# Another time table for the last three layers of a four-layer network, and a convolution on 128 rows, on one core

## The chip, the core and the metric

The kernel runs on one core of a Trainium2 chip. The time is the device time of one launch in microseconds (us). Engines: PE (TensorE, matmuls), DVE (VectorE), ACT (ScalarE), POOL (GpSimd), SP (SyncE, which here only issues transfers).

## What is computed

The input x is (128, 32, 512) in f32: 4096 rows of 512. Four layers run one after another, each as x = x + ffn(cond(x)). Cut to what matters:

```python
# layer 0
c = conv1d(x, weight, pad=4, taps=9, groups=4) + ctx[:, :, None] + bias
x = x + gelu(c @ inter_w + inter_b) @ output_w + output_b          # 512 -> 2048 -> 512
# layers 1, 2, 3: cond mixes the 32 channels of a batch with a matrix of its own
c = einsum('boi,bih->boh', agg_w, x) + agg_b[:, :, None]
# layer 1: octonion products with ternary weights, 512 -> 1360 -> 512
x = x + oct(silu(oct(c, w_gate)) * oct(c, w_up), w_down)
# layer 2: a dense product, a router over 15 logits (top 8) and a low-rank product
x = x + c @ base_W.T + base_b + lora(c, softmax(c @ router_W.T + router_b))
# layer 3: quantised
xs = bf16(c) * inv_gate; scale = max|xs| / 127; q = round(xs / scale)   # the same with inv_up
inter = clip(silu(gemm(q_gate, w_gate)) * gemm(q_up, w_up), -10, 10)
x = x + gemm(quant(bf16(inter) * inv_inter), w_down)                # 512 -> 256 -> 512
```

## The kernel before

The 4096 rows are 32 tiles of 128 rows (4 batches of 32 channels), taken in 8 groups of 4 tiles (GT = 4). To keep the precision of f32, every operand of a large product is held as a high and a low f16 part, and a product is three matmuls: high by high, low by high, high by low (lines 1401 to 1403; two at lines 1586 and 1597, where the weight is ternary and needs no low part). In general ACT or DVE makes the high part and POOL the low part, by a subtraction (hidden_low, condT_low, y_low, x_low).

**First half: layer 0, slots 0 to 127.** 16 slots make a group, and each does one of the 16 chunks of 128 hidden columns. The convolution of the next group's tiles stands between the chunks. For it the padded rows are written to memory as x_padded_high and x_padded_low and read back as x_shifted: SHIFTS = 3 copies, each moved by one column, stand above each other on 3 × 32 = 96 rows, high and low in tiles of their own. So one matmul covers three of the nine taps. For each of the 16 blocks of a tile (4 column chunks by 4 batches), 3 steps of two matmuls add up: x_shifted_high by high and low weights (64 columns) and x_shifted_low by the high weights (32 columns). Into free slots go fillers that prepare the later layers' weights (PREP_AT: the sums for the ternary scales abs_sums and mean0, mean1, mean2, and their transpositions T0a to T2).

**Second half: layers 1 to 3, from slot 128.** A round has NS = 15 slots per group: 11 chunks of layer 1, the last of them of 80 columns, and 4 slots without a chunk. In a slot with a chunk, PE does the gate product (into hidden_bank, line 1586, condT by oct_gate), then steps of other tiles, then the up product (oct_up). ACT takes Silu of the gate product (into b_rows, line 799), DVE multiplies with up (hidden), ACT rounds to hidden_high (line 812) and POOL makes hidden_low (line 937). down1 is a tile's down product of layer 1 over all 11 chunks (oct_down, line 1597), and needs the last hidden_low.

All other work is put into slots by tables, one number for each tile of a group: MIX1_AT and MIX2_AT (the mixing of channels for layers 1 and 2), DOWN1_AT, SMALL_AT (router logits and the low-rank inner product), ROUTE_AT (the router's softmax, with an Exp on ACT, line 826), BASE_AT and LORA_AT (the layer 2 products), and COND3_AT, the slot in which layer 3 of a tile begins. A number above 14 lies in the next round, beside the next group's chunks. From COND3_AT on the quantised layer of one tile goes through these steps:

- y_split, one slot ahead: ACT makes y_high and POOL y_low (line 958) of the tile.
- +0: PE mixes (cond3, lines 1401 to 1403, y by mix), ACT writes the bf16 rows (cond_bf, line 768), and POOL multiplies with the two smoothing vectors (smooth, x_gate_up, line 926).
- +1: DVE finds the maxima and scales (scales), and ACT scales and rounds (round_in, q_gate_up, lines 773 to 776).
- +2: PE transposes (turn, line 1658), DVE copies qT out (line 1264), PE does gate_up (line 1667), ACT Silu, and POOL the product with up (line 947).
- +3: DVE and ACT quantise the inner rows (inter_scale, round_inter, q_inter).
- +4: PE transposes (turn_inter, line 1675) and multiplies (down3, line 1682), POOL adds to x (line 951 and after), and SP sends the tile out.

Within a slot the code of each engine fixes the order by hand. Each engine runs its own queue in program order and waits on semaphores, so an instruction that waits stops all that stand behind it. SP issues the transfers of the layers the same way, at fixed slots.

Of the kernel before, what the change touches and what calls it, by code (L numbers as in the profile page):

```python
# [27 lines left out]
SHIFTS = 3  # L28
# [86 lines left out]
def allocate(nc, hold):  # L115
# [3 lines left out]
    def sb(name, shape, dt):  # L119
# [28 lines left out]
    h.conv = both.take("conv_steps", [SHIFTS * C, TAPS // SHIFTS, 2, C], F16)  # L148
# [18 lines left out]
    h.x3 = [first.take(f"x_shifted_{s}", [SHIFTS * C, 2, JB, XW], F16) for s in ("high", "low")]  # L167
# [15 lines left out]
    h.tapin = a0.take("tapin", [C, TAPS, C], F32)  # L183
# [138 lines left out]
def layers(nc, a, h, out):  # L322

    with ExitStack() as ctx:
# [111 lines left out]
        def _(sp):  # L436
# [43 lines left out]
            def shift_tile(n, t):  # L480
                m = GT * n + t
                wait(sp, s_cmm, m - 1)
                for s in range(2):
                    v = h.xpad[s].rearrange("(m j c) d -> m c j d", j=JB, c=C)[m]
                    for k in range(SHIFTS):
                        sp.dma_start(x3[s][C * k:C * k + C, m % 2, :, 0:XW - k], v[:, :, k:XW]).then_inc(s_x3[m % 2], 16)
# [70 lines left out]
            for n in range(L0G):  # L557
# [19 lines left out]
                if n == 4:  # L577
                    down_rows(1)
                if n == 5:
                    down_rows(0)  # L580
                if n == 6:
# [37 lines left out]
            for slot in range(ROUNDS_END):  # L619
                g, s = divmod(slot, NS)  # L620
                for k, t in due_tiles(slot, [at + 4 for at in COND3_AT]):
# [3 lines left out]
                if s == 2 and 0 < g < GROUPS:  # L625
                    rows2(g)
                if s == 3 and g + 2 < GROUPS:
                    rows1(g + 2)
                if s == 5 and 0 < g <= GROUPS:
                    rows3(g - 1)  # L630
                if s == 9 and GT <= g + 2 < GROUPS:
# [5 lines left out]
        def _(act):  # L637
# [42 lines left out]
            def prep(slot):  # L680
# [30 lines left out]
                elif slot in (38, 56):  # L711
                    turned(slot // 50, 0, 6, f"T{slot // 50}a")
                elif slot in (40, 58):
                    turned(slot // 50, 6, HK, f"T{slot // 50}b")
                elif slot == 72:
# [54 lines left out]
            def round_in(w):  # L770
                act.wait_ge(s_rec, w + 1)
                for m in range(2):
# [15 lines left out]
            def second(slot):  # L788
# [12 lines left out]
                for k, t in due_tiles(slot, COND3_AT):  # L801
                    cond3_out(GT * k + t)
                for k, t in due_tiles(slot, [at + 1 for at in COND3_AT]):
                    round_in(GT * k + t)
                for k, t in due_tiles(slot, [at + 3 for at in COND3_AT]):
# [7 lines left out]
                for k, t in due_tiles(slot, [at + 2 for at in COND3_AT]):  # L813
                    silu_out(GT * k + t)
                for at, layer, k, t in MIXES:
                    if at == slot + 2:
                        split(MIX[layer, k, t], layer, k, t)
                for k, t in due_tiles(slot, [at - 1 for at in COND3_AT]):
# [4 lines left out]
                for k in (due(slot, ROUTE_AT + 1),):  # L823
                    if k is not None:
                        act.wait_ge(s_lmax, k + 1)
                        nc.scalar.activation(h.lexp[:, :, :], h.lexp[:, :, :], ACT.Exp).then_inc(s_lexp, 1)
                late(SECOND + slot)

            act.wait_ge(s_pre, 2)
            nc.scalar.copy(h.conv[:, :, 0, :], out_bank[2][0:SHIFTS * C, 0:TAPS // SHIFTS * C].rearrange(  # L830
# [38 lines left out]
            act.wait_ge(s_late, 16 * NLATE)  # L869
            act.wait_ge(s_stage, 16 * NSTAGE)  # L870
            for slot in range(ROUNDS_END):
                second(slot)

        @block.gpsimd
        def _(pool):
            nc.gpsimd.memset(h.ones[:, :], 1.0).then_inc(s_const, 1)
# [866 lines left out]
```

## Time and profile before

| | us |
|---|---|
| median of 3 runs (lowest to highest) | 1787.3 (1785.06 to 1787.66) |
| the profiled execution | 1787.2 |
| its span | 1785.4 |

| engine | busy us | share of the span |
|---|---|---|
| PE | 1567.0 | 88% |
| POOL | 738.7 | 41% |
| DVE | 652.0 | 37% |
| ACT | 530.5 | 30% |

The mean granted clock of TensorE over the span is 0.943 of the full one. The first half ends at 855.09 us, the first down1 of the second half starts at 923.14, and the later rounds' first down1 at 1006.57, 1113.15, 1218.51, 1322.59, 1427.34, 1532.78 and 1632.61. What follows is the end of the last group, without chunks. "Idle before" in a row is the time in which the engine stood still ahead of that instruction, with what released it.

### The profile page before, as it was taken

Reading aid. Unit: us, or ns where it says so; the run is one execution under the profiler, and the core shown is the slowest. Engines: PE = TensorE matmul, PEld = TensorE weight load, DVE = VectorE, ACT = ScalarE, POOL = GpSimd, SP = SyncE. Lnnn points to the kernel's source line nnn. Section 1 sums busy time; section 2 is a strip of 40 time slices with the busy share of each in tenths; the row PEclk is TensorE's granted clock in tenths of the full one; section 3 lists DMA queues with packets and bytes.
Section 4 is the critical chain, followed back from the end, with each engine's and each line's share of the span. In section 5 each row is a group of like instructions: output and inputs, shape, how many; then the busy total and the mean of one; then the engine's idle time right before and its main releaser. Section 6 shows DMA issues by size and latency. Waiting matters only on the chain.

```text
span 1785.4 us, 26210 instructions
## 1 busy us (share of the span) xinstructions
PE 1567.0 (88%) x10806; PEld 806.8 (45%) x10806; DVE 652.0 (37%) x1340; ACT 530.5 (30%) x880; POOL 738.7 (41%) x649
## 2 busy tenths in 40 slices
PE   3889998999999999999699889899888989998552
PEld 3445443544555454544345444454445445444321
DVE  2332113322424342111122354453535445354543
ACT  1223110311311111111233344453534435353422
POOL 1432323333233433334144456464655645454432
PEclk9989988999999999999899999899999989999865
DMA  9341403323040405060300011010101100010000
GB/s 244 101 113 56 108 24 94 73 69 96 25 118 18 139 20 155 19 181 1 95 1 17 1 27 38 7 29 30 35 30 27 38 7 22 7 27 6 20 6 23
DMA packets 116876, 95.86 MB, mean 54 GB/s; under 512 B 52096, under 2 KB 92656, under 8 KB 116759
## 3 DMA queue, kind: packets, MB, share of 16 engines
q1 hardware_dynamic: 109847, 91.23, 18.5%
q10 hardware_dynamic: 6912, 2.96, 0.7%
q8 instruction: 86, 1.41, 0.3%
q14 instruction: 31, 0.25, 0.0%
HBM read 65.83 MB, written 26.94 MB: 52 GB/s over the span
## 4 chain that ended last, share of the span: by engine, by line
PE 73%; POOL 9%; DMA 6%; DVE 4%; ACT 4%; SPq 2%; issue 2%; POOLq 0%; ACTq 0%; DVEq 0%
PE hidden_bank L1586 15%; PE outs_bank L1401 7%; PE outs_bank L1597 7%; PE outs_bank L1402 7%; PE outs_bank L1403 7%; PE hidden_bank L1401 5%; PE hidden_bank L1402 5%; PE hidden_bank L1403 5%; PE aux_bank L1434 3%; DMA x_padded_low<-x_low 2%; DMA x_shifted_low<-x_padded_low 2%; PE outs_bank L1667 2%; POOL x_gate_up L926 2%; POOL y_low L958 2%; POOL x_low L898 1%
## 5 line engine op out<-in xcount | busy, mean ns | idle before, releaser
L980 POOL TENSOR_TENSOR hidden_low<-hidden,hidden_high 128x512 f16<-128x512 f32 x128 | 159.9, 1249 | 517.9 <-DVE hidden_high L1378 517.9
L859 ACT ACTIVATE hidden<-hidden_bank,b 128x512 f32<-128x512 f32 x128 | 88.0, 688 | 608.7 <-PE hidden_bank L1403 607.8
L1401 PE MATMUL hidden_bank<-condT_high,w_high 128*128 128x512 f16 x512 | 200.3, 391 | 8.5 <-ACT hidden L859 5.1
L1402 PE MATMUL hidden_bank<-condT_low,w_high 128*128 128x512 f16 x512 | 200.1, 391 | 0.0
L937 POOL TENSOR_TENSOR hidden_low<-hidden,hidden_high 128x512 f16<-128x512 f32 (+1 forms) x88 | 104.0, 1181 | 231.6 <-ACT hidden_high L812 230.8
L1403 PE MATMUL hidden_bank<-condT_high,w_low 128*128 128x512 f16 x512 | 199.6, 390 | 0.0
L1401 PE MATMUL outs_bank<-w_high,hidden_high 128*128 128x512 f16 x512 | 194.3, 380 | 0.0
L1402 PE MATMUL outs_bank<-w_low,hidden_high 128*128 128x512 f16 x512 | 194.2, 379 | 0.0
L1403 PE MATMUL outs_bank<-w_high,hidden_low 128*128 128x512 f16 x512 | 194.0, 379 | 0.0
L1378 DVE CAST hidden_high<-hidden 128x512 f16<-128x512 f32 x128 | 62.3, 486 | 348.7 <-ACT hidden L859 348.7
L1586 PE MATMUL hidden_bank<-condT_high,oct_gate 128*128 128x512 f16 (+1 forms) x352 | 134.4, 382 | 16.9 <-ACT b_rows L799 15.9
L1597 PE MATMUL outs_bank<-oct_down,hidden_high 128*128 128x512 f16 (+1 forms) x352 | 140.3, 399 | 2.7 <-POOL hidden_low L937 2.7
L1597 PE MATMUL outs_bank<-oct_down,hidden_low 128*128 128x512 f16 (+1 forms) x352 | 139.2, 395 | 0.0
L1586 PE MATMUL hidden_bank<-condT_high,oct_up 128*128 128x512 f16 (+1 forms) x352 | 137.1, 389 | 0.0
L1586 PE MATMUL hidden_bank<-condT_low,oct_up 128*128 128x512 f16 (+1 forms) x352 | 136.7, 388 | 0.0
L1586 PE MATMUL hidden_bank<-condT_low,oct_gate 128*128 128x512 f16 (+1 forms) x352 | 134.4, 382 | 0.0
L1321 DVE SCALAR_TENSOR_TENSOR hidden<-hidden_bank,oct_scales,b_rows 128x512 f32<-128x512 f32 (+1 forms) x88 | 66.0, 750 | 143.0 <-PE hidden_bank L1586 118.2
L1434 PE MATMUL aux_bank<-conv_steps,x_shifted_high 96*128 96x64 f16 x1440 | 86.8, 192 | 26.3 <-DMA x_shifted_low<-x_padded_low 26.3
L1434 PEld LDWEIGHTS aux_bank<-conv_steps,x_shifted_high 96*128 96x128 f16 x1440 | 84.8, 100 | 32.1 <-issue 29.6
L915 POOL TENSOR_TENSOR x_low<-x,x_high 128x512 f16<-128x512 f32 x60 | 70.0, 1166 | 50.0 <-ACT x_high L753 50.0
L812 ACT CAST hidden_high<-hidden 128x512 f16<-128x512 f32 (+1 forms) x88 | 54.3, 617 | 114.4 <-DVE hidden L1321 114.2
L1437 PE MATMUL aux_bank<-conv_steps,x_shifted_low 96*128 96x32 f16 x1440 | 86.4, 181 | 0.0
(244 smaller groups left out, 2841.5 us busy)
## 6 DMA issues: line engine op xcount, KB each, us to landing
x_between<-x SPq DMA_DIRECT2D x8, 1024.0 KB, 4.2
x<-x_between SPq DMA_DIRECT2D x8, 1024.0 KB, 5.4
out<-x SPq DMA_DIRECT2D x32, 256.0 KB, 2.0
x<-in_x SPq DMA_DIRECT2D x7, 1024.0 KB, 5.3
row_bias<-cond_bias SPq DMA_DIRECT2D x22, 256.0 KB, 3.8
x_shifted_high<-x_padded_high SPq DMA_DIRECT2D x32, 130.0 KB, 2.5
x_shifted_low<-x_padded_low SPq DMA_DIRECT2D x32, 130.0 KB, 3.1
x_shifted_high<-x_padded_high SPq DMA_DIRECT2D x32, 129.8 KB, 3.1
```

Of the source, the lines that this page charges most:

```text
L859: nc.scalar.activation(h32[:, f % 2, :], hid_bank[f % 2][:, :], ACT.Gelu_apprx_tanh, bias=h.b1[:, f:f + 1], scale=1.0 / WS).then_inc(s_act ...
L915: nc.gpsimd.tensor_tensor(xs[1][:, m % GT, PAD:PAD + D], xb[BUFFER[g % GT]][:, t, :], xs[0][:, m % GT, PAD:PAD + D], ALU.subtract).then_in ...
L937: nc.gpsimd.tensor_tensor(hid1[1][0:r, f, :], h32[0:r, f % 2, :], hid1[0][0:r, f, :], ALU.subtract).then_inc(s_hl1, 1)
L980: nc.gpsimd.tensor_tensor(hid[1][:, f % 3, :], h32[:, f % 2, :], hid[0][:, f % 3, :], ALU.subtract).then_inc(s_hl0, 1)
L1321: nc.vector.scalar_tensor_tensor(out=h32[0:r, f % 2, :], in0=hid_bank[1][0:r, :], scalar=h.tern[0:r, 1:2], in1=silu[0:r, :], op0=ALU.mult, ...
L1401: nc.tensor.matmul(out_ap, left[0], right[0], start=start and k == 0, stop=False)
L1402: nc.tensor.matmul(out_ap, left[0], right[1], start=False, stop=False)
L1403: ins = nc.tensor.matmul(out_ap, left[1], right[0], start=False, stop=stop and k == end)
L1434: nc.tensor.matmul(area[:, at:at + 2 * C], x3[0][:, m % 2, j, lo:lo + P], h.conv[:, g, :, :].rearrange("p w o -> p (w o)"), start=g == 0, ...
L1437: ins = nc.tensor.matmul(area[:, at:at + C], x3[1][:, m % 2, j, lo:lo + P], h.conv[:, g, 0, :], start=False, stop=g == TAPS // SHIFTS - 1)
L1586: ins = nc.tensor.matmul(bank[0:r, :], w[:, kc, f * P:f * P + r], cT[s][:, g % 2, kc, :], start=kc + s == 0, stop=kc + s == KD)
L1597: ins = nc.tensor.matmul(out_bank[o % 2], hid1[s][0:r, f, t * P:(t + 1) * P], h.down[0:r, f, :], start=f + s == 0, stop=f + s == F1C)
```

## The change

- **Convolution.** SHIFTS becomes 2 and the steps are 5 (two taps each, the last with one). x_shifted holds high and low parts in one tile of 2 × 2 × 32 = 128 rows, and a step is one matmul of 64 columns. A tile has 4 shift copies for 6. The weights conv_steps are laid out for it (a tapin with zeros between, four operations on DVE for one, two more memsets on POOL at the start).
- **Fillers.** The preparation of later weights moves by 1 to 12 slots within layer 0, and down_rows and the stage loads on SP go one group later or change places.
- **Tables of the second half.** The mixing, router, base and low-rank steps move by one or two slots. COND3_AT goes from (25, 27, 30, 34) to (26, 29, 32, 35), y_split is two slots ahead of it, and the steps of the quantised layer stand at +1, +2, +3, +4, +5 and +6.
- **Order in a slot.** cond3 on PE goes from the slot's middle to its end, and cond3_out on ACT to the end too, behind the router's Exp. Layer 2's mixing goes behind down1. On POOL the product with up stands ahead of the chunk's hidden_low.
- **Waits.** s_late (small rows of layers 2 and 3) is waited for where it is first needed: on ACT at slot 26 of the second half instead of its start, on POOL at 16 for 1, on DVE at 15 for 0. ACT no longer waits for s_stage.

```diff
-SHIFTS = 3
+SHIFTS = 2
+STEPS = -(-TAPS // SHIFTS)
...
 PREP_AT = {"h1": 13, "h2": 15, "logits": 17, "attT": 21, "mix0": 23, "mix1": 25, "mix2": 27, "mixb": 29, "mixc": 31,
-           "mean0": 34, "T0a": 37, "T0b": 39, "mean1": 51, "T1a": 55, "T1b": 57, "mean2": 68, "T2": 71}
-LATE_AT = {"base01": 129, "base23": 130, "gu01": 131, "gu23": 132, "dn": 134, "AR": 136, "B": 139}
+           "mean0": 36, "T0a": 41, "T0b": 43, "mean1": 52, "T1a": 57, "T1b": 59, "mean2": 77, "T2": 81}
+LATE_AT = {"base01": 129, "base23": 130, "gu01": 131, "gu23": 132, "dn": 133, "AR": 135, "B": 139}
...
-PLACE_AT = {0: 41, 1: 59}
-DOWN_AT = {1: 74, 0: 86}
+PLACE_AT = {0: 45, 1: 61}
+DOWN_AT = {1: 83, 0: 98}
...
-MIX1_AT = (5, 7, 9, 10)
+MIX1_AT = (6, 8, 9, 10)
 DOWN1_AT = (11, 12, 13, 14)
-MIX2_AT = (13, 14, 15, 16)
-SMALL_AT = (17, 18)
-ROUTE_AT = 18
-BASE_AT = (20, 21, 24, 25)
-PLUS_AT = (20, 21, 22, 24)
-LORAT_AT = 23
-LORA_AT = (23, 23, 24, 25)
-COND3_AT = (25, 27, 30, 34)
-ROUNDS_END = NS * (GROUPS - 1) + COND3_AT[-1] + 5
+MIX2_AT = (12, 13, 14, 15)
+SMALL_AT = (15, 16)
+ROUTE_AT = 16
+BASE_AT = (19, 20, 23, 24)
+PLUS_AT = (16, 18, 19, 21)
+LORAT_AT = 22
+LORA_AT = (22, 22, 23, 24)
+COND3_AT = (26, 29, 32, 35)
+SMOOTH, SCALES, ROUND, TURN, SILU, INTER, LAST = 1, 2, 2, 3, 4, 5, 6
+ROUNDS_END = NS * (GROUPS - 1) + COND3_AT[-1] + LAST + 1
...
-                elif slot in (33, 50):
+                elif slot in (PREP_AT["mean0"] - 1, PREP_AT["mean1"] - 1):
                     abs_sums(slot // 50)
...
             act.wait_ge(s_oread, GT * L0G)
-            act.wait_ge(s_late, 16 * NLATE)
-            act.wait_ge(s_stage, 16 * NSTAGE)
             for slot in range(ROUNDS_END):
+                if slot == COND3_AT[0]:
+                    act.wait_ge(s_late, 16 * NLATE)
                 second(slot)
...
-                        for g in range(TAPS // SHIFTS):
+                        for g in range(STEPS):
                             lo = k * P + SHIFTS * g
-                            nc.tensor.matmul(area[:, at:at + 2 * C], x3[0][:, m % 2, j, lo:lo + P],
-                                             h.conv[:, g, :, :].rearrange("p w o -> p (w o)"), start=g == 0,
-                                             stop=False)
-                            ins = nc.tensor.matmul(area[:, at:at + C], x3[1][:, m % 2, j, lo:lo + P], h.conv[:, g, 0, :],
-                                                   start=False, stop=g == TAPS // SHIFTS - 1)
+                            ins = nc.tensor.matmul(area[:, at:at + 2 * C], x3[:, m % 2, j, lo:lo + P],
+                                                   h.conv[:, g, :, :].rearrange("p w o -> p (w o)"), start=g == 0,
+                                                   stop=g == STEPS - 1)
```

What this does to the order on PE at the first down1 of a group, beside the next group's last chunk. Before, the base and low-rank products of the group before stand ahead of it (loraT is the transposed inner product of the low-rank part):

```order
L1402 MATMUL outs_bank<-base_low,condT_high 128x512
L1403 MATMUL outs_bank<-base_high,condT_low 128x512
L1401 MATMUL outs_bank<-lora_b_high,loraT_high 128x512 [waits s_ll]
L1402 MATMUL outs_bank<-lora_b_low,loraT_high 128x512
L1403 MATMUL outs_bank<-lora_b_high,loraT_low 128x512
L1597 MATMUL outs_bank<-oct_down,hidden_high 128x512 [waits s_oread,s_hl1]
L1597 MATMUL outs_bank<-oct_down,hidden_low 128x512
```

Of the changed kernel, the same place on PE:

```order
L1602 MATMUL hidden_bank<-condT_high,oct_up 80x512
L1602 MATMUL hidden_bank<-condT_low,oct_up 80x512
L1691 MATMUL aux_bank<-identb,q_inter 128x128 [waits s_ll,s_dread,s_hA,s_qi]
L1691 MATMUL aux_bank<-identb,q_inter 128x128
L1613 MATMUL outs_bank<-oct_down,hidden_high 128x512 [waits s_oread,s_hl1]
L1613 MATMUL outs_bank<-oct_down,hidden_low 128x512
```

The products of layer 2 have gone to earlier slots, and the last chunk's up product (80 rows) is followed by turn_inter's two transpositions and then by down1.

On ACT, around the router's Exp in the second half, before (b_rows is the Silu of a chunk, cond_bf the rows that cond3_out writes):

```order
L799 ACTIVATE b_rows<-hidden_bank,oct_scales 128x512 [waits s_gate]
L768 ACTIVATE cond_bf_161<-outs_bank,tile_bias 128x512 [waits s_amm]
L812 CAST hidden_high<-hidden_89 128x512 [waits s_h32]
L826 ACT_TABLE_LOAD
L826 ACTIVATE logit_exp<-logit_exp 128x60 [waits s_lmax]
L799 ACT_TABLE_LOAD
```

And of the changed kernel:

```order
L806 ACTIVATE b_rows<-hidden_bank,oct_scales 128x512 [waits s_gate]
L819 CAST hidden_high<-hidden_89 128x512 [waits s_h32]
L833 ACT_TABLE_LOAD
L833 ACTIVATE logit_exp<-logit_exp 128x60 [waits s_lmax]
L774 ACTIVATE cond_bf_160<-outs_bank,tile_bias 128x512 [waits s_amm]
L806 ACT_TABLE_LOAD
```

cond_bf has moved from ahead of the chunk's hidden_high to behind the Exp, between the two table loads.

## Rows read from the trace of the kernel before

**Rows 1.** Windows: stretch, us long, busy (instructions) of PE, PEld, DVE, ACT, POOL, PEclk, DMA, GB/s.
```profile
0.00:855.09 855.09, 798.65 (x6290) 408.30 (x6291) 248.49 (x498) 156.84 (x271) 286.48 (x245) 0.98 0.32 86
855.09:923.14 68.05, 48.40 (x272) 25.53 (x273) 15.07 (x28) 25.09 (x38) 22.44 (x23) 0.87 0.24 63
923.14:1006.57 83.43, 81.67 (x480) 41.79 (x481) 24.26 (x52) 29.48 (x47) 37.12 (x33) 0.98 0.05 10
1006.57:1632.61 626.04, 558.10 (x3338) 290.02 (x3336) 298.48 (x620) 272.79 (x448) 336.93 (x300) 0.96 0.08 24
1632.61:1785.40 152.79, 80.21 (x430) 41.19 (x428) 65.68 (x142) 46.34 (x76) 55.72 (x51) 0.71 0.04 15
```

**Rows 2.** PE's waits over the span: engine, line, waited for: us in total, times, longest us.
```profile
PE outs_bank L1401 <- POOL y_low L958: 57.7, 23, 5.5
PE outs_bank L1658 <- ACT q_gate_up L776: 39.1, 13, 6.4
PE aux_bank L1434 <- DMA x_shifted_low<-x_padded_low: 26.3, 7, 13.7
PE hidden_bank L1586 <- ACT b_rows L799: 15.9, 1, 15.9
```

**Rows 3.** Time line of PE, convolution and mixing: start us, us, what [idle before <-releaser].
```profile
88.60 0.19 PE L1434 MATMUL aux_bank<-conv_steps,x_shifted_high 96*128 96x64 f16 x1 [4.10 <-DMA x_shifted_low<-x_padded_low]
...
88.66 0.19 PE L1434 MATMUL aux_bank<-conv_steps,x_shifted_high 96*128 96x64 f16 x1
...
1099.33 0.22 PE L1401 MATMUL aux_bank<-mix_block_high,x_high 128*128 128x128 f16 x1
1099.38 0.22 PE L1402 MATMUL aux_bank<-mix_block_low,x_high 128*128 128x128 f16 x1
```

**Rows 4.** Time line of PE in the first half, the filler mean0.
```profile
292.56 0.56 PE L1395 MATMUL aux_bank<-abs_sums,ones 128*128 128x2 f32 x2 [7.55 <-DVE abs_sums L1064]
...
298.04 0.38 PE L1401 MATMUL outs_bank<-w_high,hidden_high 128*128 128x512 f16 x1
```

**Rows 5.** Time line of PE in one round: its ends and its waits over 1 us.
```profile
1113.15 0.38 PE L1597 MATMUL outs_bank<-oct_down,hidden_high 128*128 128x512 f16 x1
...
1120.26 0.23 PE L1658 MATMUL outs_bank<-identb,q_gate_up 128*128 128x128 bf16 x1 [2.20 <-ACT q_gate_up L776]
...
1123.11 0.61 PE L1401 MATMUL outs_bank<-y_high,mix_high 128*128 128x512 f16 x1 [2.11 <-POOL y_low L958]
...
1149.97 0.39 PE L1401 MATMUL outs_bank<-y_high,mix_high 128*128 128x512 f16 x1 [3.74 <-POOL y_low L958]
...
1174.23 0.39 PE L1401 MATMUL outs_bank<-y_high,mix_high 128*128 128x512 f16 x1 [1.61 <-POOL y_low L958]
...
1197.18 0.30 PE L1625 MATMUL aux_bank<-identf,lora_in 128*128 128x128 f32 x1 [1.76 <-DVE lora_in L1248]
...
1218.51 0.38 PE L1597 MATMUL outs_bank<-oct_down,hidden_high 128*128 128x512 f16 x1
```

**Rows 6.** Time line of PE, the first and the second down1 of group 0.
```profile
923.14 0.61 PE L1597 MATMUL outs_bank<-oct_down,hidden_high 128*128 128x512 f16 x1 [2.72 <-POOL hidden_low L937]
...
929.33 0.28 PE L1443 MATMUL aux_bank<-identf,stage_B 128*128 128x128 f32 x1
...
929.77 0.38 PE L1597 MATMUL outs_bank<-oct_down,hidden_high 128*128 128x512 f16 x1
...
934.52 0.22 PE L1401 MATMUL aux_bank<-mix_high,x_high 128*128 128x128 f16 x1
```

**Rows 7.** Time line of PE in the tail: the last two cond3 and a gate_up.
```profile
1742.74 0.61 PE L1401 MATMUL outs_bank<-y_high,mix_high 128*128 128x512 f16 x1 [3.96 <-POOL y_low L958]
...
1761.74 0.61 PE L1401 MATMUL outs_bank<-y_high,mix_high 128*128 128x512 f16 x1 [1.35 <-POOL y_low L958]
...
1772.26 0.40 PE L1667 MATMUL outs_bank<-gate_up,qT 128*128 128x256 bf16 x1 [0.79 <-DVE qT L1264]
```

**Rows 8.** Time line of ACT at the router's Exp: the table load ahead of it.
```profile
1178.24 1.28 ACT L826 ACT_TABLE_LOAD   x1
```

More of the change, by code:

```diff
@@ L147, in allocate @@
     both = Room(nc, max(first.at, second.at))
-    h.conv = both.take("conv_steps", [SHIFTS * C, TAPS // SHIFTS, 2, C], F16)
+    h.conv = both.take("conv_steps", [P, STEPS, 2, C], F16)
     h.b1 = both.take("b1", [P, F0C], F32)
@@ L620, in _ @@
                 g, s = divmod(slot, NS)
-                for k, t in due_tiles(slot, [at + 4 for at in COND3_AT]):
+                for k, t in due_tiles(slot, cond3_at(LAST)):
                     sp.wait_ge(s_fin, GT * k + t + 1)
@@ L812, in second @@
                     nc.scalar.copy(hid1[0][0:r, f, :], h32[0:r, f % 2, :]).then_inc(s_hh1, 1)
[L813 to L818, printed above, removed]
+                for key, (k, t) in [(key, key[2:]) for key in MIXES]:
+                    if key[1] == 1 and key[0] == slot + 2:
+                        split(MIX[1, k, t], 1, k, t)
+                    if key[1] == 2 and NS * k + DOWN1_AT[t] == slot:
+                        split(MIX[2, k, t], 2, k, t)
+                for k, t in due_tiles(slot, cond3_at(-2)):
                     y_split(k, t)
@@ L930, in second @@
                 chunked = g < GROUPS and f < F1C
-                for k, t in due_tiles(slot, COND3_AT):
-                    if not chunked or f != F1C - 1:
-                        smooth(GT * k + t)
+                for k, t in due_tiles(slot, cond3_at(SMOOTH)):
+                    smooth(GT * k + t)
+                for k, t in due_tiles(slot, cond3_at(SILU)):
+                    pool.wait_ge(s_sg, GT * k + t + 1)
+                    nc.gpsimd.tensor_tensor(h.gt[:, :], h.gt[:, :], h.ut[:, :], ALU.mult).then_inc(s_it, 1)
                 if chunked:
@@ L959, in second @@
                                             ALU.subtract).then_inc(s_yl, 1)
+                for k, t in due_tiles(slot, cond3_at(LAST)):
+                    y = xb[BUFFER[k % GT]][:, t, :]
+                    pool.wait_ge(s_dread, GT * k + t + 1)
+                    nc.gpsimd.tensor_tensor(y, y, h.o3[:, :], ALU.add).then_inc(s_fin, 1)
                 for k, t in due_tiles(slot, PLUS_AT):
@@ L1325, in second @@
                     down1(k, t)
-                for k, t in due_tiles(slot, [at + 2 for at in COND3_AT]):
+                for at, layer, k, t in MIXES:
+                    if at == slot and layer == 2:
+                        mixed(MIX[layer, k, t], layer, k, t)
+                for k, t in due_tiles(slot, cond3_at(TURN)):
                     gate_up(GT * k + t)
-                for k, t in due_tiles(slot, [at + 4 for at in COND3_AT]):
+                for k, t in due_tiles(slot, cond3_at(LAST)):
                     down3(GT * k + t)
@@ L1387, in _ @@
             for slot in range(ROUNDS_END):
+                if slot == SMALL_AT[0]:
+                    dve.wait_ge(s_late, 16 * NLATE)
                 second(slot)
@@ L1709, in _ @@
                     down1(k, t)
-                for k, t in due_tiles(slot, [at + 2 for at in COND3_AT]):
+                for at, layer, k, t in MIXES:
+                    if at == slot and layer == 2:
+                        mixed(MIX[layer, k, t], layer, k, t, SECOND + slot)
+                for k, t in due_tiles(slot, cond3_at(TURN)):
                     gate_up(GT * k + t)
-                for k, t in due_tiles(slot, [at + 4 for at in COND3_AT]):
+                for k, t in due_tiles(slot, cond3_at(LAST)):
                     down3(GT * k + t)
@@ L1719, in _ @@
                     lora(k, t)
+                for k, t in due_tiles(slot, COND3_AT):
+                    cond3(k, t)
                 prep(SECOND + slot)
```

125 lines of the change are left out of this document (63 added, 62 removed).

## The prediction

> **What bounds the kernel now.** I read the stretches first [rows 1]: TensorE (PE) is busy in 798.65 of 855.09 us of the first half, in 81.67 of 83.43 in the first round of the second half, in 558.10 of 626.04 in the six rounds behind it, but in 80.21 of 152.79 in the tail. No other engine is above 54% in the rounds. So PE's own instructions set the time, and what can be had is the number of them, the gaps between them, and the clock behind a gap. Second, the table of PE's waits [rows 2]: the largest groups are y_low (57.7 us in 23 waits), q_gate_up (39.1 in 13), the shifted copies (26.3 in 7) and one wait of 15.9. Third, the time line of PE around each of these, which tells whether a wait stands alone or with a clock that has fallen behind it. The profiled execution took 1787.2 us with a span of 1785.4, 1.8 us around it; the median of the runs is 1787.3, so a sum made against the span carries over as it is.
>
> **Convolution, matmuls.** A tile has 16 blocks. Before: 3 steps of 2 matmuls (96 rows; 64 and 32 columns wide), 96 per tile. After: 5 steps of 1 matmul (128 rows, 64 wide), 80. Two steps start at 88.60 and 88.66 [rows 3]; read with the next ones of the same line, a step is 0.055 us, two matmuls of 0.0275 each. Sixteen fewer are 0.44 us a tile; of 32 tiles the first 4 lie under the waits at the start, 28 count: −12.3 us. What I don't see in a row is a 128-row load behind a 64-wide matmul. Bounds: were the load to cost by rows, 128/96 × 0.0275 = 0.0367 each, 80 of them 2.93 us a tile in place of 96 × 0.0275 = 2.64, so +8.4 over 28 tiles, 20.7 worse than taken. The farthest row is a 128-row matmul that is also 128 wide, 1099.33 to 1099.38 [rows 3], 0.055 each: 80 × 0.055 = 4.4, +50. A gain beyond 12.3 I exclude: none of the 80 is narrower or has fewer rows than one of the 96. I take 0.0275, since the matmuls of 64 and of 32 columns follow each other evenly, so width isn't what spaces them at these sizes.
>
> The Trainium skill, "TensorE: Matmul & The Clock Gate", section "LDWEIGHTS (loading the stationary operand)", says that a load's time goes with the columns of the stationary block and not with the rows it contracts over; both kernels load 128 columns, so by that rule the 128 rows cost nothing and the gain is the full 12.3, where the pricing by rows gives +8.4. The figure printed there (columns / 1.2, in ns) would be 107 ns per load, and the trace has a conv matmul each 27.5 ns, so I use the rule's direction only.
>
> **Convolution, copies.** Six shift copies a tile become four (130 KB each). PE waits 26.3 us for them in 7 waits, the longest 13.7 [rows 2]; 4.10 at 88.60 [rows 3]. These waits come at the start and where copies queue behind other transfers. Bounds: 0 (the wait is for what queues ahead) and −26.3 (all gone). I take a third, as the copies' number falls by one: −9.
>
> **Fillers of the first half.** The row 292.56 [rows 4] waits 7.55 for abs_sums, the sums over a weight whose transfer starts as a group ends and so moves along with PE; until 298.04 the engine then runs at the lower clock, 12 passes in 5.06 us where 12 of about 0.216 us are 2.59: 2.5 lost. The change puts abs_sums from slot 33 to 35 and mean0 from 34 to 36; two slots of 855.09 / 128 = 6.7 us [rows 1] are 13.4, more than the 7.55, so the wait is covered: −10.0 (bound: 0, if the transfer too comes later). Other small waits of the kind, about −1.5. The down_rows on SP's queue move a stage later, with their consumers (83, 98 for 74, 86). What hides them is the slack of whole groups; no term.
>
> First half: −12.3 − 9 − 10.0 − 1.5 = −32.8.
>
> **Start of the second half.** One wait of 15.9 us, PE on ACT's b_rows [rows 2]; the granted clock of that stretch is 0.87 [rows 1]. ACT waits at the start of the second half for the semaphores s_late and s_stage, transfers of which it needs the first in cond3_out, and behind that wait in its queue stands the Silu of the first chunk (b_rows), for which PE's second gate product waits. The change moves these waits to the slots of first use (ACT 26, POOL 16, DVE 15); a slot lasts 83.43 / 15 = 5.6 us or more, so 80 us and more of cover lie ahead of them. The whole wait goes, and 1.8 of slow clock behind it: −17.8. If the next late thing is near, at worst half returns (+8).
>
> **The first round, 923.14 to 1006.57** [rows 1]. It loses a wait for lora_in like that of 1197.18 (1.76) [rows 5] and cond3(0), which moves behind its end (0.65), and gains one of the kind of 923.14 [rows 6]. There the first down1 of a group waits 2.72 for the last hidden_low, because nothing stands between the last oct_up matmul and it; 923.14 to 929.33 is then 6.19 where the next down1, 929.77 to 934.52, took 4.75: 2.72 + 1.44 = 4.16. In sum +1.7. Until now lora and base of the group before stood there and hid that chain (DVE, ACT, POOL: over 2 us); the order of the changed kernel puts only two small transpositions of q_inter there. So this price comes in every round.
>
> **Six rounds, 1006.57 to 1632.61: 626.04 us** [rows 1], 104.3 each. Idle are 626.04 − 558.10 = 67.9, 11.3 a round; the round 1113.15 to 1218.51 (105.36) shows them: 2.20 for q_gate_up, 2.11, 3.74 and 1.61 for y_low, 1.76 for lora_in, 11.42 [rows 5]. At full clock the busy time is 558.10 × 0.96 = 535.8, 89.3 a round. That is the floor. After: y's split goes a slot further ahead of cond3, so the y_low waits go; turn comes 3 slots behind cond3 instead of 2, and its chain (cond3_out, smooth, scales, round) has a slot of about 6.5 us per step: the q_gate_up wait goes; lora_in gains a slot of distance: goes. New: the 4.16 above, with turn_inter ahead. What is late next: ACT does cond3_out of a tile behind the router's Exp in its slot, with a table load of 1.28 on either side [rows 8], so that slot's Silu and turn are near, 1.0; turn(3) and turn_inter(2) in the one slot, 1.5; turn(0) in a slot without chunk, 0.3; the rest, DVE and POOL in each other's way, 0.7. Together 3.5. Round: 89.3 + 4.2 + 3.5 = 97.0, six of them 582, so −44. Bounds: 89.3 + 4.2 = 93.5 (−65), and the old 104.3 (0).
>
> **Tail, 1632.61 to 1785.40.** No chunks fill it; a chain sets it: cond3 to cond3 19.0 (1742.74, 1761.74), and cond3 to gate_up 10.5 (1761.74 to 1772.26) [rows 7]. Afterwards cond3 of a tile stands behind gate_up of the one before: 10.5 + 1.9 for gate_up itself, with 1.0 for the inner product's matmuls about 13, so near 6 less for each of the last steps; against it the LAST add stands ahead of the product on POOL in the last tiles (1.9) and the tables end three slots later. I take −4, bounds −10 and +10.
>
> **Sum.** −32.8 − 17.8 + 1.7 − 44 − 4 = −96.9; 1787.2 − 96.9 = 1690.3, so **1690**.
>
> **Rivals.**
> A. The rounds keep their length: the chain isn't bound by its start but by ACT, DVE and POOL, and with tighter PE each wait only moves to the next consumer. For it: POOL is at 54% and DVE at 48% of the rounds [rows 1], and each removed wait asks them to be earlier. Against: none is near full, and the step distance grows. Price: the −44 goes, 1734.
> B. The 128-row loads are priced by rows (96 to 128): +20.7, 1711, up to 1752 by the far row [rows 3]. Against: the engine's loads in the layers have 128 rows and no sign of a slower pace than the columns give.
> C. Slower than before. The four turns a round wait as the worst one now does, 6.4 [rows 2], since turn stands in PE's queue ahead of the chunk's up matmuls and everything behind it stops: a round is 89.3 + 4.2 + 4 × 6.4 + 3 of clock = 122, and the time 1690 + 6 × 25 = 1840. It decides once a round is 97/6 = 16 us over the forecast, that is above 113. The long waits of this kind stand where PE had nothing else to do; in the rounds the one at 1120.26 is 2.20 [rows 5], and it gets a slot more.
>
> **How the numbers follow.** Forecast 0.76, A 0.09, B 0.11, C 0.03, nothing gained at all 0.01. A and B lie below the time before, so faster holds 0.96, same 0.01, slower 0.03; 0.2% of this time is 3.6 us, about what a measurement can tell from no change. The forecast's own spread: the copies ±9, the rounds +15 to −20, the tail −6 to +14, not all to one side: 1664 to 1716. The range is stretched over B's middle: 1664 to 1722; A, C and B's far end are left out.
>
> **What the profile would show.** A conv tile of 2.2 us (2.9 in B). No wait of 7.5 at mean0 and none of 15.9 at the first chunk of the second half. No y_low in the table of waits in the rounds; a wait of about 2.7 for hidden_low at each first down1; rounds of 97 (104 in A, 113 and more in C); a tail of about 149. The prediction would be wrong if PE's clock falls at other places in the rounds, if the copies still hold the start, or if turn_inter ahead of down1 waits for q_inter itself, over 3 us a round.

## The result and the profile after

| | us |
|---|---|
| before, median of 4 runs | 1786.18 (1780.63 to 1787.66) |
| after, median of 4 runs | 1670.98 (1670.15 to 1674.21) |
| ratio after to before, with its 95% interval | 0.9364 (0.9339 to 0.9388) |
| the profiled execution after, and its span | 1670.59, 1668.9 |

The change takes 115 us off; the forecast was 1690 in a range of 1664 to 1722, 97 us off. By stages, cut at the same places as before (the first oct_gate, the first down1 of the first, the second and the last group), the windows of the changed kernel are these, in the columns of [rows 1]:

```profile
0.00:820.75 820.75, 781.20 (x5780) 396.91 (x5781) 244.81 (x501) 156.94 (x271) 281.72 (x247) 0.98 0.28 80
820.75:871.51 50.76, 46.56 (x273) 25.16 (x273) 15.08 (x28) 25.07 (x38) 22.43 (x23) 1.00 0.32 84
871.51:957.73 86.22, 81.42 (x477) 41.49 (x477) 25.63 (x53) 28.21 (x46) 36.69 (x33) 0.98 0.05 9
957.73:1524.00 566.27, 543.75 (x3334) 286.89 (x3335) 305.54 (x619) 267.42 (x448) 331.86 (x298) 0.98 0.09 26
1524.00:1668.90 144.90, 78.75 (x434) 40.95 (x434) 64.55 (x142) 46.19 (x77) 56.64 (x52) 0.75 0.05 17
```

| stage | before | after | difference | forecast |
|---|---|---|---|---|
| first half | 855.09 | 820.75 | −34.3 | −32.8 |
| start of the second half | 68.05 | 50.76 | −17.3 | −17.8 |
| first round | 83.43 | 86.22 | +2.8 | +1.7 |
| six rounds | 626.04 | 566.27 | −59.8 | −44 |
| tail | 152.79 | 144.90 | −7.9 | −4 |

So 16 of the 19.6 us by which the sum of the forecast stayed behind the spans lie in the six rounds. PE's waits after, in the columns of [rows 2]:

```profile
PE outs_bank L1674 <- ACT q_gate_up L783: 44.3, 12, 8.3
PE aux_bank L1453 <- DMA x_shifted<-x_padded_low: 20.6, 4, 11.7
PE outs_bank L1613 <- POOL hidden_low L951: 20.0, 8, 2.7
PE aux_bank L1691 <- ACT q_inter L793: 13.2, 10, 5.5
...
PE hidden_bank L1602 <- ACT b_rows L806: 4.3, 8, 1.8
```

y_low, with 57.7 us the largest group of [rows 2], is gone from the view, and so are the 15.9 for b_rows and the 7.55 at mean0. hidden_low, before one wait of 2.7, is now 20.0 us in 8 waits, one at each group's first down1. Of the 44.3 for q_gate_up, 40.6 lie in the tail, where they were 25.9 before and y_low's waits were 13.7. One round of the changed kernel on PE's time line, its two ends and all its waits, to set beside [rows 5]:

```profile
1052.62 0.39 PE L1613 MATMUL outs_bank<-oct_down,hidden_high 128*128 128x512 f16 x1 [2.40 <-POOL hidden_low L951]
...
1099.02 0.38 PE L1602 MATMUL hidden_bank<-condT_high,oct_gate 128*128 128x512 f16 x1 [0.35 <-ACT b_rows L806]
...
1125.56 0.62 PE L1674 MATMUL outs_bank<-identb,q_gate_up 128*128 128x128 bf16 x8 [0.73 <-ACT q_gate_up L783]
...
1126.55 0.28 PE L1691 MATMUL aux_bank<-identb,q_inter 128*128 128x128 bf16 x2 [0.37 <-ACT q_inter L793]
...
1147.98 0.39 PE L1613 MATMUL outs_bank<-oct_down,hidden_high 128*128 128x512 f16 x1 [2.40 <-POOL hidden_low L951]
```

The round is 95.36 us for 105.36. Its waits are 3.85 in place of 11.42: 1.45 small ones and the new 2.40. Why that one is there, the last rows of PE, DVE, ACT and POOL ahead of it show:

```profile
1049.52 0.38 PE L1602 MATMUL hidden_bank<-condT_low,oct_up 128*80 128x512 f16 x1
1049.93 0.28 PE L1691 MATMUL aux_bank<-identb,q_inter 128*128 128x128 bf16 x2
...
1049.94 0.75 DVE L1330 SCALAR_TENSOR_TENSOR hidden<-hidden_bank,oct_scales,b_rows 80x512 f32<-80x512 f32 x1 [0.42 <-PE hidden_bank L1602]
...
1050.72 0.62 ACT L819 CAST hidden_high<-hidden 80x512 f16<-80x512 f32 x1 [0.34 <-DVE hidden L1330]
...
1051.42 1.15 POOL L951 TENSOR_TENSOR hidden_low<-hidden,hidden_high 80x512 f16<-80x512 f32 x1 [3.98 <-ACT hidden_high L819]
```

From the end of oct_up three engines work one after another (DVE 0.75, ACT 0.62 and POOL 1.15 us), and PE has only two transpositions of q_inter to do meanwhile.

### The profile page after: what moved, and what is told of

Its sections match the earlier page's. It is cut to its first block, busy times and chain, and to the rows that moved or that the text cites. A ratio compares the mean times of both kernels' runs of the same rounds, so it can differ in the third digit from the quotient of the medians.

```text
span 1668.9 us, 25193 instructions
## 1 busy us (share of the span) xinstructions
PE 1531.7 (92%) x10296; PEld 791.4 (47%) x10296; DVE 655.6 (39%) x1343; ACT 523.8 (31%) x880; POOL 729.3 (44%) x651
## 4 chain that ended last, share of the span: by engine, by line
PE 80%; DVE 4%; POOL 4%; ACT 4%; issue 3%; DMA 3%; SPq 1%; POOLq 0%; ACTq 0%; DVEq 0%
PE hidden_bank L1602 15%; PE outs_bank L1613 10%; PE outs_bank L1420 8%; PE outs_bank L1421 8%; PE outs_bank L1422 8%; PE hidden_bank L1420 6%; PE hidden_bank L1421 6%; PE hidden_bank L1422 6%; PE aux_bank L1453 4%; PE outs_bank L1683 2%; PE aux_bank L1420 1%; PE aux_bank L1421 1%; PE aux_bank L1422 1%; DMA x_shifted<-x_padded_low 1%; DMA x_padded_low<-x_low 1%
## 5 line engine op out<-in xcount | busy, mean ns | idle before, releaser
L990 POOL TENSOR_TENSOR hidden_low<-hidden,hidden_high 128x512 f16<-128x512 f32 x128 | 156.2, 1221 | 488.6 <-DVE hidden_high L1395 488.6
L1602 PE MATMUL hidden_bank<-condT_high,oct_up 128*128 128x512 f16 (+1 forms) x352 | 133.4, 379 | 0.0
L1453 PE MATMUL aux_bank<-conv_steps,x_shifted 128*128 128x64 f16 x2400 | 79.6, 197 | 20.6 <-DMA x_shifted<-x_padded_low 20.6
L932 POOL TENSOR_TENSOR condT_low<-cond,condT_high 128x512 f16<-128x512 f32 x60 | 69.3, 1155 | 64.7 <-ACT condT_high L763 64.7
L1453 PEld LDWEIGHTS aux_bank<-conv_steps,x_shifted 128*128 128x128 f16 x2400 | 78.5, 101 | 27.9 <-issue 21.8
L806 ACT ACTIVATE b_rows<-hidden_bank,oct_scales 128x512 f32<-128x512 f32 (+1 forms) x88 | 60.3, 685 | 77.0 <-PE hidden_bank L1602 76.8
```

The source lines that it names most:

```text
L932: nc.gpsimd.tensor_tensor(low, by_chunk(c32[:, m % 2, :]), high, ALU.subtract).then_inc(s_cl, 1)
L990: nc.gpsimd.tensor_tensor(hid[1][:, f % 3, :], h32[:, f % 2, :], hid[0][:, f % 3, :], ALU.subtract).then_inc(s_hl0, 1)
L1453: ins = nc.tensor.matmul(area[:, at:at + 2 * C], x3[:, m % 2, j, lo:lo + P], h.conv[:, g, :, :].rearrange("p w o -> p (w o)"), start=g == ...
L1602: ins = nc.tensor.matmul(bank[0:r, :], w[:, kc, f * P:f * P + r], cT[s][:, g % 2, kc, :], start=kc + s == 0, stop=kc + s == KD)
```

## The experiments

The twelve kernels ask four things: do the parts add up; what in the tables carries the rounds, with the place of cond3 and the cover of down1; what sets the pace of the convolution; and what the fillers do beside the rest. Each gain below is against the kernel before on the same chip.

**The four parts, each alone.** The edit of the first is the convolution's piece of the diff, of the third the pieces of PREP_AT, PLACE_AT, DOWN_AT and of SP's down_rows, of the fourth all the rest but the waits. The second is this, with the same on POOL and DVE at their first use:

```diff
             act.wait_ge(s_oread, GT * L0G)
-            act.wait_ge(s_late, 16 * NLATE)
-            act.wait_ge(s_stage, 16 * NSTAGE)
             for slot in range(ROUNDS_END):
+                if slot == COND3_AT[0]:
+                    act.wait_ge(s_late, 16 * NLATE)
                 second(slot)
```

> The kernel before with the new convolution alone (80 matmuls of 128 rows, 4 copies a tile). Theory, the parts add: a conv tile 2.33 us for 2.61 over 28 tiles is 7.8 us, and the copies' waits fall from 29.6 to about 22, 7.8 us: 16 us off, about 1770. The rival, that the changed kernel owes its first half to the fillers and that copies only wait elsewhere: 8 us off, about 1778. Loads priced by rows would give 1794.

> The kernel before with s_late waited for at the slots of first use (ACT 25, POOL 20, DVE 17) and no s_stage on ACT. Theory: the 15.9 us wait and 1.5 of slow clock behind it go and nothing takes their place, 17 us off, about 1769. Rival: the transfers are late for the fillers of slots 129 to 139 too, and half comes back, about 1777.

> The kernel before with the new slots of PREP_AT, PLACE_AT, DOWN_AT and of SP's down_rows alone. Theory: the wait of 7.55 at mean0 with its 2.5 of slow clock goes and 1 to 2 more: 11 us off, about 1775. Rival: abs_sums waits for its transfer two slots later as well, no change, 1786.

> The kernel before with the second half's tables and order in a slot alone (convolution, fillers of layer 0 and the s_late waits as before). Theory: the six rounds take 566 us for 626, the first 86 for 83, the tail 145 for 153: 65 us off, about 1721. Rival: part of what the rounds gained comes from the earlier start of ACT and POOL in the second half, 45 us off, about 1741.

Before is 1784.96 in these four (13 runs).

| kernel | median us | ratio (95% interval) | off |
|---|---|---|---|
| convolution alone | 1768.85 | 0.9898 (0.987 to 0.9925) | 16.1 |
| waits alone | 1771.71 | 0.9914 (0.9886 to 0.9941) | 13.3 |
| fillers alone | 1778.47 | 0.9955 (0.9933 to 0.9976) | 6.5 |
| tables alone | 1722.82 | 0.9646 (0.9619 to 0.9674) | 62.1 |

Convolution and tables did what was expected of them, and the tables' rival (1741) is refuted. The waits brought 13.3 for an expected 17 and the fillers 6.5 for 11; both lie nearer to their theory than to the rival. The medians add to 98.0 of 115. The traces add better: the first half ends 19.4 us earlier with the convolution alone and 10.5 with the fillers alone; the first chunk to the first down1 takes 50.78 for 68.05 with the waits alone, to 0.02 us what the whole change shows (which of the two semaphores held ACT there, s_late or s_stage, this kernel doesn't tell, as it drops both); the tables' six rounds take 564.54, their first round 85.99, their tail 146.97. That sums to some 112 of the 116.5 in the spans. Such a sum is good to a few us: the first half is the same code in four of the kernels and takes 852.09 to 855.80 in their profiled executions. Part of the rest is the tail of the kernel before: with the same code it took 152.79 in the execution of [rows 1] and this in the kernel with the waits alone:

```profile
855.80:906.58 50.78, 46.62 (x272) 25.05 (x272) 15.07 (x28) 25.07 (x38) 22.42 (x23) 1.00 0.35 84
1614.40:1770.80 156.40, 85.47 (x430) 42.71 (x428) 65.77 (x142) 46.34 (x76) 55.67 (x51) 0.69 0.04 14
```

The clock (0.69 for 0.71) and PE's busy time differ, 85.47 for 80.21, not the work. The convolution's and the fillers' kernels have 156.45 and 156.33. The gains of the four spans add to 105.2 of 116.5, and these three longer tails are 10.8 of the missing 11.3. With four intervals of some 4.5 us to either side, the 17 us between the sum of medians and the whole can't be split further.

**Which part of the tables carries the rounds.** Three edits. The kernel before with y's split one slot earlier (on ACT, and the same on POOL):

```diff
-                for k, t in due_tiles(slot, [at - 1 for at in COND3_AT]):
+                for k, t in due_tiles(slot, [at - 2 for at in COND3_AT]):
                     y_split(k, t)
```

> The kernel before with y_split two slots ahead of cond3 in place of one, nothing else. Theory 1, the rounds' gain comes from y's split: the three y_low waits of a round (2.11, 3.74, 1.61) and the slow clock behind two of them (about 2) go, six rounds lose 9 each, about 1730. Theory 2, it comes from the longer way from cond3 to turn: cond3 then runs earlier on PE but turn still waits for the chain behind it, the q_gate_up waits grow by most of what the y_low waits lose, and the time is 1770 or more.

The changed kernel with the opposite, cond3_at(-1) for cond3_at(-2):

> The changed kernel with y_split one slot ahead of cond3 again. Theory 1: y_low waits of 2 to 4 us come back before three of four cond3, about 45 us more, 1715. Theory 2: cond3 now stands at the end of its slot, so one slot ahead is nearly the distance of before plus half a slot, and the time stays within 5 us of 1671.

The changed kernel with the steps nearer:

```diff
-SMOOTH, SCALES, ROUND, TURN, SILU, INTER, LAST = 1, 2, 2, 3, 4, 5, 6
+SMOOTH, SCALES, ROUND, TURN, SILU, INTER, LAST = 1, 1, 1, 2, 3, 4, 5
```

> The changed kernel with every step from scales on one slot nearer to cond3 (scales and round at +1, turn at +2, Silu +3, inner rounding +4, last +5). Theory 1: the chain cond3_out, smooth, scales, round takes 10 us and more, so turn waits some us at each of four places, but the y split keeps its gain: 30 us more, 1700. Theory 2, that the longer way is what carries the gain: the rounds go back to 104, 1730 or more.

| kernel | median us | ratio (95% interval) | against before | six rounds |
|---|---|---|---|---|
| before, split early | 1726.34 | 0.966 (0.9621 to 0.97) | −59.9 | 577.74 |
| after, split late | 1666.92 | 0.9327 (0.9288 to 0.9365) | −119.3 | 566.50 |
| after, turn nearer | 1815.25 | 1.0157 (1.0119 to 1.0196) | +29.0 | 695.02 |

One number on two engines gives the kernel before 60 us, nearly as much as all tables together (62.1). That is what theory 1 expected. 48.3 of them are in the six rounds, and 7.2 in the tail, which is 145.55. A round is then 96.3 to 97.7 (the last 94.8), and its waits are these:

```profile
1205.03 0.63 PE L1658 MATMUL outs_bank<-identb,q_gate_up 128*128 128x128 bf16 x8 [2.19 <-ACT q_gate_up L776]
...
1206.53 0.58 PE L1401 MATMUL outs_bank<-y_high,mix_high 128*128 128x512 f16 x1 [0.88 <-DVE qT L1264]
...
1274.41 0.30 PE L1625 MATMUL aux_bank<-identf,lora_in 128*128 128x128 f32 x1 [1.91 <-DVE lora_in L1248]
```

The three waits for y_low are gone, and the one for q_gate_up has kept its size (2.20 before): cond3 starts earlier, and of what the waits for y_low lost only one of 0.88 for qT has come in their place. But in the changed kernel the same number is indifferent (1666.92, its interval holds 0.9364): there cond3 stands at its slot's end, and one slot ahead is far enough. The cond3 that comes nearest to its y_low in that kernel:

```profile
1184.42 1.17 POOL L964 TENSOR_TENSOR y_low<-x,y_high 128x512 f16<-128x512 f32 x1
...
1187.26 0.38 PE L1420 MATMUL outs_bank<-y_high,mix_high 128*128 128x512 f16 x1
```

y_low is ready 1.7 us ahead of it; ahead of the other three cond3 of the round it is 1.8, 2.5 and 4.7. With cond3 in mid-slot (the kernel under "The place of cond3") the same four start 3.3 to 9.4 us earlier after the round's first down1, each by more than this margin, so with both the waits should be back; a kernel with both was not run. This was theory 2's statement, so each theory was half right: what counts is the time between y's split and cond3, and either half of the change brings it.

The third kernel is slower than the kernel before, as in rival C of the prediction, by an edit of one slot, though C's price was another one: it had four waits of 6.4 at turn, and here they are 3.02, 2.14, 2.56 and 0.96. 144 us are lost against the changed kernel; my 30 was far too small, and so was theory 2's round of 104: it is 116. The chain behind cond3 no longer fits ahead of turn:

```profile
1211.63 0.34 PE L1674 MATMUL outs_bank<-identb,q_gate_up 128*128 128x128 bf16 x3 [3.02 <-ACT q_gate_up L783]
...
1234.11 0.62 PE L1674 MATMUL outs_bank<-identb,q_gate_up 128*128 128x128 bf16 x8 [2.14 <-ACT q_gate_up L783]
...
1236.82 0.27 PE L1691 MATMUL aux_bank<-identb,q_inter 128*128 128x128 bf16 x2 [2.08 <-issue]
...
1258.56 0.62 PE L1674 MATMUL outs_bank<-identb,q_gate_up 128*128 128x128 bf16 x8 [2.56 <-ACT q_gate_up L783]
...
1283.09 0.37 PE L1691 MATMUL aux_bank<-identb,q_inter 128*128 128x128 bf16 x2 [3.21 <-DVE loraT_low L1312]
```

All its waits of one round, ten, are 19.6 us, where the changed kernel has 3.85; PE's busy time in the six rounds grows from 543.75 to 578.38 at a clock of 0.94 for 0.98, another 5.8 a round. With cond3 at its slot's end and turn in mid-slot at +2 there is a slot and a half between them, where the kernel before has two and the changed one two and a half. So with these tables cond3 may only stand at its slot's end together with the longer steps; without them the kernel is slower than before. How much of the loss is turn's distance and how much the three steps that now share slot +1, this kernel doesn't tell apart.

**The place of cond3.** The changed kernel with cond3 on PE behind the turns, in mid-slot, and cond3_out ahead of the chunk's cast on ACT:

> The changed kernel with cond3 on PE in the middle of its slot again, behind the turns, and cond3_out ahead of the chunk's hidden_high on ACT. Theory, the end of the slot is what keeps cond3 clear of the qT copy of the tile before and of y: three cond3 a round wait about 0.9 each for qT, and ACT waits in front of the chunk's cast, 4 us a round, 1700. Rival, that the place in the slot is indifferent once y is split two slots ahead, or better since turn gets half a slot more: 1665 to 1673.

1679.13, 0.9421 (0.9386 to 0.9456), 104.2 off where the whole change takes 115. The round is 96.18. Three cond3 wait for the copy of qT, as expected, and the wait at down1 shrinks to 1.68:

```profile
1053.14 0.39 PE L1613 MATMUL outs_bank<-oct_down,hidden_high 128*128 128x512 f16 x1 [1.68 <-POOL hidden_low L951]
...
1070.82 0.38 PE L1420 MATMUL outs_bank<-y_high,mix_high 128*128 128x512 f16 x1 [0.92 <-DVE qT L1273]
...
1091.63 0.38 PE L1420 MATMUL outs_bank<-y_high,mix_high 128*128 128x512 f16 x1 [0.83 <-DVE qT L1273]
...
1108.68 0.38 PE L1420 MATMUL outs_bank<-y_high,mix_high 128*128 128x512 f16 x1 [0.84 <-DVE qT L1273]
```

The 4 us a round that I expected are 0.8. The waits of a round grow by 2.59 for qT less 0.72 at down1, and ACT's early cond3_out adds no more than 0.08 (the wait for b_rows is 0.43 for 0.35). Against it, the eight slow matmuls of 512 columns that follow each wait of 2.40 in the changed kernel, some 1.7 us, are missing here behind four of the five waits of 1.65 to 1.68. The interval reaches from 0.9386, just at the upper end of the changed kernel's, so that it is slower rests on the trace.

**The cover of down1.** The remedy for the new wait would be work in its place. The products of layer 2 for a group's last tile go one slot later, between the last oct_up and the first down1:

```diff
-BASE_AT = (19, 20, 23, 24)
+BASE_AT = (19, 20, 23, 25)
-LORA_AT = (22, 22, 23, 24)
+LORA_AT = (22, 22, 23, 25)
```

> The changed kernel with the base and low-rank products of a group's last tile one slot later (BASE_AT 25 and LORA_AT 25 for 24), so that they stand between the last up product and the first down1. Theory, the hidden_low wait of 2.4 and the slow clock behind it (1.6) are the price of the missing cover: seven rounds lose 4.0 each, 28 us off, about 1643. Rival, that the wait only moves, to the lora product or to the y split of the last tile, which has a slot less: 1665 or more.

1636.5 (1636.2 to 1641.3), ratio 0.9167 (0.9133 to 0.92). That is faster than both kernels, 149.7 us off where the change takes 115, and 7 better than expected; in the trace the rounds give 25.1 more, the first round 2.9, the tail 4.1. A round's end, with down1 behind lora's product and without a wait, and its six rounds and tail:

```profile
1315.38 0.38 PE L1422 MATMUL outs_bank<-lora_b_high,loraT_low 128*128 128x512 f16 x1
1315.59 0.28 PE L1691 MATMUL aux_bank<-identb,q_inter 128*128 128x128 bf16 x2
1315.70 0.38 PE L1613 MATMUL outs_bank<-oct_down,hidden_high 128*128 128x512 f16 x1
```

```profile
952.54:1493.72 541.18, 533.35 (x3335) 285.16 (x3334) 301.28 (x618) 266.33 (x448) 331.87 (x298) 1.00 0.09 27
1493.72:1634.50 140.78, 77.40 (x437) 40.67 (x434) 65.52 (x144) 46.09 (x77) 56.69 (x52) 0.76 0.05 18
```

A round is 90.9 for 95.4, 4.5 less: 2.40 of wait, and most of the rest slow clock, as in the changed kernel eight matmuls behind such a wait take 0.43 us from start to start for 0.22. PE is busy in 533.35 of 541.18 us at full clock, so the floor of a round is 533.35 / 6 = 88.9.

**The convolution's pace.** Two kernels with one run each, 1670.74 and 1664.54, are read for their traces only. The first leaves the last shift copy of the low parts out of the sum, the second leaves out the low weights in three of the five steps.

```diff
-nc.tensor.matmul(area[:, at:at + 2 * C], x3[:, m % 2, j, lo:lo + P], h.conv[:, g, :, :]...
+nc.tensor.matmul(area[:, at:at + 2 * C], x3[0:96, m % 2, j, lo:lo + P], h.conv[0:96, g, :, :]...
```

> The changed kernel whose 80 conv matmuls a tile contract over 96 of the 128 rows only (the last copy of the low parts is left out of the sum). It is read from the trace: a conv tile without a wait took 2.33 us (92.47 to 94.80), 0.0291 a matmul. Theory, the width of 64 columns sets the pace: 2.33 again. Rival, the rows do: 80 times the 0.0272 of before, 2.18. The time then differs by 28 times 0.15, 4 us.

```diff
-nc.tensor.matmul(area[:, at:at + 2 * C], x3[:, m % 2, j, lo:lo + P], h.conv[:, g, :, :]...
+nc.tensor.matmul(area[:, at:at + (2 if g in (0, STEPS - 1) else 1) * C], x3[:, m % 2, j, lo:lo + P],
+                 h.conv[:, g, :, :]...[:, 0:(2 if g in (0, STEPS - 1) else 1) * C]...
```

> The changed kernel with three of the five steps of a block 32 columns wide (the low weights are left out there), so that 48 of the 80 matmuls of a tile are 32 wide, with 128 rows. Theory, width sets the pace: with 0.0291 for 64 columns and a mean of 0.0272 for the pairs of before, 32 columns are 0.0253, and the tile takes 32 x 0.0291 + 48 x 0.0253 = 2.15 us. Rival, the rows: 2.33 again.

A conv tile and the row behind it, of the changed kernel, of the one with 96 rows, and of the one with narrow steps (a merged row prints the shape of its first matmul; 48 of these 80 are 32 wide):

```profile
92.47 2.50 PE L1453 MATMUL aux_bank<-conv_steps,x_shifted 128*128 128x64 f16 x80
94.80 0.38 PE L1420 MATMUL hidden_bank<-condT_high,w_high 128*128 128x512 f16 x1
```

```profile
92.38 2.50 PE L1453 MATMUL aux_bank<-conv_steps,x_shifted 96*128 96x64 f16 x80
94.72 0.38 PE L1420 MATMUL hidden_bank<-condT_high,w_high 128*128 128x512 f16 x1
```

```profile
109.56 2.30 PE L1453 MATMUL aux_bank<-conv_steps,x_shifted 128*128 128x64 f16 x80
111.70 0.38 PE L1420 MATMUL hidden_bank<-condT_high,w_high 128*128 128x512 f16 x1
```

From start to start 2.33, 2.34 and 2.14 us. The rows cost nothing; the width does. A matmul of 64 columns takes 2.33 / 80 = 0.0291; if it keeps that among narrow ones, one of 32 takes (2.14 − 32 × 0.0291) / 48 = 0.0252, and their mean, 0.0272, is what the kernel before shows (its tile from 193.97 to 196.58, 2.61 / 96 = 0.0272). The single starts of that kernel's tiles say the same more weakly: behind a matmul of 64 columns the next follows after 0.0284 in the mean of some 1200, behind one of 32 after 0.0260.

**The fillers beside the rest.** The changed kernel with the old slots of the fillers:

> The changed kernel with the old slots of PREP_AT, PLACE_AT, DOWN_AT and SP's down_rows. Theory, the parts add in the first half: the wait of 7.5 to 8.5 at mean0 and the slow clock behind it are back, 11 us more by the trace, 1682 (the run of the fillers alone gained 6.5). Rival, that the fillers matter more beside the shorter convolution, since the copies and SP's queue are nearer the edge: 1688 or more.

1679.46, 0.9419 (0.9387 to 0.9451), 8.5 above the changed kernel's 1670.98, though the two intervals touch (0.9387 and 0.9388). The wait at mean0 is back with 8.71; in the trace the first half is 7.4 us longer, 828.12 for 820.75, not 11. Part of the difference is chance: in the first 60 us the code of both is the same, and there this execution waits 12.7 us for copies where that of the changed kernel waits 17.2. The rest of the fillers' effect is one copy wait for another. The first two rows are of this kernel, the last one of the changed kernel:

```profile
276.19 0.34 PE L1415 MATMUL aux_bank<-abs_sums,ones 128*128 128x2 f32 x1 [8.71 <-DVE abs_sums L1075]
...
398.84 0.33 PE L1454 MATMUL aux_bank<-conv_steps,x_shifted 128*128 128x64 f16 x6 [2.58 <-DMA x_shifted<-x_padded_low]
```

```profile
671.71 0.32 PE L1453 MATMUL aux_bank<-conv_steps,x_shifted 128*128 128x64 f16 x3 [2.92 <-DMA x_shifted<-x_padded_low]
```

With the slow tile behind it (3.54 for 2.33) the new one costs 4.1; behind the old one of 2.58 no matmul is slow. The kernel before has 3.38 at 417.62, the fillers alone 0.56 there and 2.85 at 694.28: the wait has moved with the fillers, in both pairs.

## Why the prediction was right, and where its sizes were off

The sign was right, the time lies in the range, and the large waits went and came where they were forecast. The start and the first round came within 1.1 us of their terms. The pace of the conv matmuls was reasoned wrong, and the first half came within 1.5 us partly by luck. By its own steps:

- **Convolution, matmuls: mis-sized.** −12.3 was forecast, −7.8 came (28 × 0.28). The failed step is "width isn't what spaces them at these sizes": a mean over 64 and 32 columns was given to matmuls that are all 64 wide. Even spacing in the printed digits (0.03, 0.03, 0.02) could not carry that statement. Rival B, loads priced by rows, is refuted: 96 and 128 rows take 2.34 and 2.33. This is what the Trainium skill says in "TensorE: Matmul & The Clock Gate", section "LDWEIGHTS (loading the stationary operand)": the columns of the block count, the contracted rows don't. The traces agree for the rows; the block has 128 columns in all these kernels.
- **Copies.** −9 forecast; the groups of waits for x_shifted fell from 29.6 to 21.8, −7.8. Most of them come in the first 60 us, where the profiled executions with six copies a tile wait 20.0 to 22.1 us and those with four 10.4 to 17.4, so the size of this gain is good to some 3 us.
- **Fillers.** −11.5 forecast (10.0 and 1.5). The two waits for abs_sums, 7.55 and 0.74, went, with 2.5 of slow clock: −10.8. "No term" for SP's moved down_rows was right only on balance: one copy wait went and another came. That this queue's order is the cause was not tested apart.
- **The sum of the first half: luck.** By these measured sizes it would have gained 26.4, and it gained 34.3. The rest had no term: from start to start and less the waits, the matmuls of 512 columns take 6.5 us less (2.5 of them counted above), the conv matmuls 10.9 less (7.8 counted, and 1.1 more is the width in the first four tiles), and other waits 0.8. So some 6 are slow clock. That −34.3 stands beside a forecast of −32.8 comes of terms 6.4 too large together and of 7.9 without a term. And the first half varies between executions: 852.09 to 855.80 in four kernels with the old code for it, 818.15 to 825.51 in five with the new.
- **Start.** −17.8 forecast, −17.3 here, −17.3 in the kernel with the waits alone. Right.
- **First down1.** 4.16 forecast from [rows 6]; in the rounds 2.40 of wait, and with its cover 4.5 come back. Right.
- **Six rounds: the residual was mis-sized.** "Together 3.5": the small waits of a round are 1.45. PE's busy time was right, 543.75 / 6 = 90.6 where 89.3 + 1.44 = 90.7 had been put; its idle time was 3.75 a round, not 2.72 + 3.5 = 6.2. That is 15 of the 16 us. Of the four guesses, the first was right in place and too large: behind Exp, cond_bf and the second table load, the Silu ends late and the gate product at 1099.02 waits 0.35, not 1.0. Turn beside turn_inter costs 0.73 + 0.37 rather than 1.5. The other two, 0.3 and 0.7, don't appear on PE.
- **What the spacing brings.** The prediction gave the gain to both y's earlier split and turn's longer distance. In the kernel before the split alone brings most of it, 577.74 of the six rounds for 626.04, where the whole change has 566.27. With down1 covered they are 541.18, so the new wait eats 25 of the 37 us that the rest of the tables brings.
- **Tail.** −4 forecast, −7.9 against the profiled execution of before and −11.5 against the same code in three other kernels; the prediction had put no term for the split, and that alone takes the tail to 145.55. How much of the rest is the spread of executions (3.6 us for the same code) stays open.

Rival A (the rounds keep their length) is refuted by the rounds. Rival C did not occur, and the kernel with turn one slot nearer shows that the margin was less than one slot.

## What to carry to other kernels

Before a whole table is moved, ask which single distance ends the waits: here one number on two engines was worth 60 us, and most other moves only had to keep pace with one another. When a step is moved away, look at what it covered: the products of layer 2 had hidden a chain of three engines, and putting one tile's worth back took another 34 us off. And when small instructions change their width, price each width from rows of its own, not from the mean of a mixture.

## What the runs showed of the hardware

The pace of back-to-back conv matmuls depends on the columns that stream through, weakly: 0.0291 us at 64 and about 0.0252 at 32, half the width for 13% less time, and not on the contracted rows, 96 or 128. And a wait of 2.4 us cost 4.5 a round: in the changed kernel eight matmuls behind it took 0.43 us from start to start for 0.22, at the lower clock level (granted clock 0.50 from 1053.30 to 1056.60); behind four of five waits of 1.65 to 1.68 at the same place, with cond3 in mid-slot, none did, and in the kernel with the cover the granted clock of the rounds is 1.00.
